# Decoder layer: last down products in parts, norms as multiply and add, 26 unread products left out

**Trace summary.** How to read it: one execution, slowest core, us unless ns; L and a number is a source line. 1 busy time by engine, 2 the same in 40 slices (tenths; PEclk the granted TensorE clock), 3 DMA queues, 4 the chain that set the end, 5 groups by cost and what they waited for, 6 DMA issues and landing times.

```text
span 892.1 us, 19002 instructions
## 1 busy us (share of the span) xinstructions
PE 781.0 (88%) x7674; PEld 626.6 (70%) x7674; DVE 569.2 (64%) x933; ACT 404.3 (45%) x617; POOL 425.7 (48%) x524
## 2 busy tenths in 40 slices
PE   5779668899998989999999999999989989779874
PEld 5556456677786777777777778777868777556664
DVE  1526246667777777777786767777766678475452
ACT  2224422554545545454555554555534454355320
POOL 3413542136455463636373745556462647214564
PEclk9779768999999999999999999999988999799997
DMA  8975537755746475765747475746466362350000
GB/s 186 149 135 96 71 54 98 101 90 81 108 68 109 60 109 77 107 84 90 103 69 106 67 108 75 113 64 111 62 94 85 54 115 37 65 56 3 13 13 25
DMA packets 72871, 73.80 MB, mean 83 GB/s; under 512 B 8208, under 2 KB 66384, under 8 KB 72784
## 3 DMA queue, kind: packets, MB, share of 16 engines
q1 hardware_dynamic: 71920, 71.53, 52.8%
q10 hardware_dynamic: 864, 1.05, 0.5%
HBM read 17.43 MB, written 4.19 MB: 24 GB/s over the span
## 4 chain that ended last, share of the span: by engine, by line
PE 65%; DVE 17%; POOL 8%; issue 3%; ACT 2%; DMA 2%; SPq 2%; POOLq 0%; DVEq 0%
PE general L409 17%; DVE row_max L697 10%; PE general L565 9%; PE summed L518 8%; PE general L575 6%; PE score L473 4%; PE logit L500 4%; PE score L486 4%; POOL rows L812 4%; PE score L475 4%; PE general L534 3%; PE score L477 2%; DMA stack_ks<-p_lo 2%; POOL probs L794 1%; DVE p_lo L680 1%
## 5 line engine op out<-in xcount | busy, mean ns | idle before, releaser
L697 DVE TENSOR_REDUCE row_max<-score 128x4 f32<-128x1024 f32 (+1 forms) x251 | 274.1, 1092 | 148.5 <-PE score L486 93.9
L635 ACT ACTIVATE probs<-logit 128x768 f32<-128x768 f32 (+1 forms) x250 | 228.9, 916 | 178.9 <-PE logit L500 177.1
L794 POOL TENSOR_SCALAR_AFFINE_SELECT probs<-probs 128x512 f32<-128x512 f32 x128 | 81.2, 640 | 142.9 <-ACT probs L635 142.6
L565 PE MATMUL general<-t_hi_x,gate_up 128*128 128x256 f32 x384 | 97.2, 292 | 2.4 <-DVE t_lo_x L671 2.1
L565 PE MATMUL general<-t_lo_x,gate_up 128*128 128x256 f32 x384 | 92.8, 281 | 0.0
L628 ACT COPY o_un<-summed 128x256 f32<-128x256 f32 x128 | 47.7, 373 | 76.2 <-PE summed L518 74.8
L565 PEld LDWEIGHTS general<-t_hi_x,gate_up 128*128 128x128 f32 x384 | 73.4, 191 | 4.3 <-DVE t_lo_x L671 2.3
L809 POOL TENSOR_SCALAR ve<-moments_s 128x2 f32<-128x2 f32 x16 | 3.8, 235 | 152.2 <-DVE moments_s L751 152.2
L565 PEld LDWEIGHTS general<-t_lo_x,gate_up 128*128 128x128 f32 x384 | 73.6, 192 | 0.0
L409 PE MATMUL general<-t_hi_x,w_hi 128*128 128x256 f32 x192 | 60.9, 317 | 13.1 <-POOL t_lo_x L779 11.7
L473 PE MATMUL score<-stack_kc,stack_qc 48*128 48x256 f32 x448 | 57.8, 337 | 12.8 <-DVE row_max L697 9.3
(11 more groups left out here) (130 smaller groups left out, 1966.6 us busy)
## 6 DMA issues: line engine op xcount, KB each, us to landing
stack_qs<-p_hi SPq DMA_DIRECT2D x66, 128.0 KB, 4.2
stack_ks<-p_hi SPq DMA_DIRECT2D x66, 128.0 KB, 4.2
stack_qc<-p_hi SPq DMA_DIRECT2D x60, 128.0 KB, 4.2
stack_kc<-p_hi SPq DMA_DIRECT2D x60, 128.0 KB, 4.1
stack_qs<-p_lo SPq DMA_DIRECT2D x34, 128.0 KB, 5.2
stack_ks<-p_lo SPq DMA_DIRECT2D x34, 128.0 KB, 5.3
landed_ctx<-ctxt_dram SPq DMA_DIRECT2D x16, 256.0 KB, 4.5
rows<-x_dram SPq DMA_DIRECT2D x16, 256.0 KB, 5.3
```

Source lines behind the costliest of these rows:

```text
L565: last = nc.tensor.matmul(two(bank)[:, c, :], gate_up[:, int(kind == "up"), k, h * P:(h + 1) * P], part[:, k, :], start=(k == 0 and part i ...
L635: nc.scalar.activation(probs[:, PAIR_AT[step], :, 0:width], sides[SIDE[step]][:, :, 0:width], ACT.Exp, scale=CROSS_SCALE if what == "c" el ...
L697: nc.vector.tensor_reduce(dst, src, AX, ALU.max, negate=True).then_inc(sem["row_max"], 1)
L794: nc.gpsimd.affine_select(out=blocks, in_=blocks, compare_op=ALU.is_ge, fill=0.0, base=0, pattern=[[0, 2], [0, 2], [1, P]], channel_multip ...
```

**Timings so far.**

- median of 3 runs: 892.62 us (890.35 to 896.49)
- the profiled execution: 893.86 us, its span 892.1 us
- TensorE busy (share): 781.0 us (88%)
- VectorE, ScalarE, GpSimd busy: 569.2, 404.3, 425.7 us
- mean granted clock of TensorE: 0.945
- chain that ended last, by engine: PE 65%, DVE 17%, POOL 8%

**Reference program.**

```python
x = layernorm(x + self_attention(x))           # (x - mean) / sqrt(var + 1e-5)
x = layernorm(x + cross_attention(x, ctx))
gate, up = x @ wg.T, x @ wu.T                  # 256 -> 768
x = layernorm(x + (silu(gate) * up) @ wd.T)    # 768 -> 256
```

**Patch.**

`FILLERS` is emptied, so the 26 products are gone. For the last two sequences (14 and 15) `down` becomes three steps `part`, one for each third of `hidden`, into a PSUM tensor that the exponentials no longer use, ordered half by half so that the norm's moments can begin with the first 128 tokens. The last third of the last sequence is split by ScalarE and VectorE (`low`) instead of GpSimd. In five norms (`APPLIED`) VectorE, not GpSimd, makes the normed rows (`apply`), and the last two stores go out in halves. All other norms on GpSimd are written as `x * rstd + shift` with `shift = -mean * rstd`, which adds two operations on 128x2 elements to each. Places of many steps are moved, by 0.1 to 5 units of the axis, and the steps of GpSimd and VectorE that follow `up`, `transpose` and `value` are put off differently. The tables of moved places are cut here.

```diff
-FILLERS = {-0.35: 10, 10.05: 4, 11.05: 4, 12.05: 4, 13.05: 4}
+FILLERS = {}
+TAIL = (SEQS - 2, SEQS - 1)
+LOWS = ((SEQS - 1, KK - 1),)
+APPLIED = (("s", 1), ("s", SEQS - 1), ("c", SEQS - 1), ("y", SEQS - 2), ("y", SEQS - 1))
+FILLED = {}
...
-LATER = {"act": {}, "dve": {"transpose": 0.62, "project": 0.62, "gate": 0.62, "up": 0.62, "value": 0.52, "maxima": 0.1}, "pool": {"up": 0.2, "split": 0.3, "transpose": 0.2}, "sp": {}}
+LATER = {"act": {}, "dve": {"transpose": 0.62, "project": 0.62, "gate": 0.62, "up": 0.62, "value": 0.62, "maxima": 0.1}, "pool": {"transpose": 0.3, "up": 0.3, "split": 0.3}, "sp": {}}
...
+                if kind == "part":
...
+                    for m in range(TT):
+                        tok = slice(m * P, (m + 1) * P)
+                        for k in (2 * i, 2 * i + 1):
+                            for part in (h_hi, h_lo):
+                                last = nc.tensor.matmul(sides[TAIL_SIDE[n]][:, m, 0:D], part[:, k, tok], down_w[:, k, :],
+                                                        start=(k == 0 and part is h_hi), stop=(k == HK - 1 and part is h_lo))
+                        if i == KK - 1 or m == TT - 1:
+                            last.then_inc(sem["parts"], 1)
...
+                if kind == "low":
...
+                    nc.scalar.activation(h_hi[:, 2 * i:2 * i + 2, :], mine[:], ACT.Identity).then_inc(sem["high"], 1)
...
+                if kind == "low":
...
+                    nc.vector.tensor_tensor(lo, mine[:], hi.bitcast(f32), ALU.subtract).then_inc(sem["hidden_late"], 1)
+                if kind == "apply":
...
+                    for m in range(TT):
+                        nc.vector.tensor_scalar(mine[:, m, :], mine[:, m, :], mo[:, m, 0:1], rstd[:, m:m + 1],
+                                                ALU.subtract, ALU.mult).then_inc(sem["applied"], 1)
+                if kind == "norm" and what == "y" and n in TAIL:
+                    mine = rows[n % ROWS]
+                    for m in range(TT):
+                        dve.wait_ge(sem["parts"], AFTER[("part", "", n, KK - 1), "parts"] - TT + 1 + m)
+                        settle(nc.vector.scalar_tensor_tensor(out=mine[:, m, :], in0=sides[TAIL_SIDE[n]][:, m, 0:D], scalar=0.5 * QSCALE ** 3,
+                                                              in1=mine[:, m, :], op0=ALU.mult, op1=ALU.add))
+                        settle(nc.vector.bn_stats(bn[:, m, :], mine[:, m, :]))
...
+                    if (what, n) in APPLIED:
+                        settle(nc.gpsimd.tensor_scalar(ve[:], mo[:, :, 1], EPS, None, ALU.add))
+                        nc.gpsimd.tensor_tensor(rstd[:], ve[:], half[:], ALU.pow).then_inc(sem["normed"], 1)
+                        continue
+                    nc.gpsimd.tensor_scalar(minus[:], mo[:, :, 0], -1.0, None, ALU.mult)
                     settle(nc.gpsimd.tensor_scalar(ve[:], mo[:, :, 1], EPS, None, ALU.add))
                     settle(nc.gpsimd.tensor_tensor(rstd[:], ve[:], half[:], ALU.pow))
+                    settle(nc.gpsimd.tensor_tensor(shift[:], minus[:], rstd[:], ALU.mult))
                     for m in range(TT):
-                        last = nc.gpsimd.tensor_scalar(mine[:, m, :], mine[:, m, :], mo[:, m, 0:1], rstd[:, m:m + 1], ALU.subtract, ALU.mult)
+                        last = nc.gpsimd.tensor_scalar(mine[:, m, :], mine[:, m, :], rstd[:, m:m + 1], shift[:, m:m + 1], ALU.mult, ALU.add)
```

More of the change, by code:

```diff
@@ L53, with stands @@
     ("normalise", "c", 0): ("c", 19.5), ("normalise", "c", 1): ("c", 20.51), ("turn", "c"): ("c", 21.4), ("output", "c"): ("c", 22.4),
[3 rows of a table removed]
[4 rows of a table added]
 }
 ELSEWHERE = {
[5 rows of a table removed]
[L65 to L68, removed]
[4 rows of a table removed]
-}
-LATER = {"act": {}, "dve": {"transpose": 0.62, "project": 0.62, "gate": 0.62, "up": 0.62, "value": 0.52, "maxima": 0.1}, "pool": {"up": 0.2, "split": 0.3, "transpose": 0.2}, "sp": {}}
[6 rows of a table added]
+    ("gate", "", 1): {0: 28.75, 1: 30.65, 2: 30.95, 12: 30.85, 13: 29.7, 14: 28.7, 15: 25.75},
+    ("up", "", 1): {0: 30.55, 12: 32.4, 13: 30.75, 14: 28.75, 15: 25.75}, ("gate", "", 2): {3: 33.4, 12: 32.6, 13: 31.7, 14: 29.7, 15: 25.8},
+    ("up", "", 2): {3: 33.9, 13: 31.75, 14: 29.75, 15: 25.85}, ("down", ""): {2: 35.7, 13: 32.9, 14: 30.9, 15: 25.9},
+    ("norm", "y"): {0: 36.6, 13: 32.95, 14: 33.0, 15: 28.85}, ("split", "ctx"): {0: -20, 1: -12.5, 12: -10.55, 14: -10.3, 15: -10.6},
[6 rows of a table added]
+    ("low", "", 2): {0: 27.4, 1: 26.8, 3: 28.9, 12: 27.9, 14: 27.4, 15: 26.9}, ("part", "", 0): {14: 30.4, 15: 27.0},
+    ("part", "", 1): {1: 29.9, 2: 30.9, 14: 30.55, 15: 27.1}, ("part", "", 2): {0: 31.7, 2: 31.8, 3: 31.7, 14: 30.6, 15: 27.2},
+}
+LATER = {"act": {}, "dve": {"transpose": 0.62, "project": 0.62, "gate": 0.62, "up": 0.62, "value": 0.62, "maxima": 0.1}, "pool": {"transpose": 0.3, "up": 0.3, "split": 0.3}, "sp": {}}
+def stands(place, n):
+    if place[0] == "low":
+        return (n, place[2]) in LOWS
+    if place[0] == "part":
+        return n in TAIL
+    if place[0] == "apply":
+        return (place[1], n) in APPLIED
+    return place[0] != "down" or n not in TAIL
 def schedule():
@@ L109, in schedule @@
             part = place[2] if len(place) == 3 else 0
+            if not stands(place, n):
+                continue
             put(t0 + ELSEWHERE.get(place, {}).get(n, offset), place[0], place[1], n, part)
@@ L173, in signals @@
         if what == "y":
-            out[f"stored{n % ROWS}"] = 16
+            out[f"stored{n % ROWS}"] = 32 if (what, n) in APPLIED else 16
         if what == "s":
@@ L178, in signals @@
         out["residual"] = 1
-    if kind == "up":
+    if kind == "up" and (n, i) not in LOWS:
         out["hidden"] = 1
+    if kind == "low":
+        out["high"] = out["hidden_late"] = 1
+    if kind == "part":
+        out["parts"] = 1 if i < KK - 1 else TT
+    if kind == "apply":
+        out["applied"] = TT
     if kind == "prepare":
@@ L190 @@
 NAMES = sorted({name for step in STEPS for name in signals(step)})
-RAISED_BY = {"made": "pe", "scores": "pe", "logits": "pe", "summed": "pe", "high": "act", "exps": "act", "unweighed": "act", "drained_act": "act",
-             "weight_high": "act", "drained": "dve", "row_max": "dve", "stats": "dve", "prepared": "dve", "prepared_later": "pool",
+RAISED_BY = {"made": "pe", "scores": "pe", "logits": "pe", "summed": "pe", "parts": "pe", "high": "act", "exps": "act", "unweighed": "act", "drained_act": "act",
+             "weight_high": "act", "drained": "dve", "row_max": "dve", "stats": "dve", "prepared": "dve", "hidden_late": "dve", "applied": "dve", "prepared_later": "pool",
              "masked": "pool", "split": "pool", "normed": "pool", "residual": "pool", "hidden": "pool", "ffn_made": "pool"}
@@ L235, with rounded, normal @@
         SIDE_USED[step] = next((other for other in reversed(SCORES) if SIDE[other] == SIDE[step]), None)
+def rounded(n, i):
+    if (n, i) in LOWS:
+        return "hidden_late", AFTER[("low", "", n, i), "hidden_late"]
+    return "hidden", AFTER[("up", "", n, i), "hidden"]
+def normal(what, n):
+    if (what, n) in APPLIED:
+        return "applied", AFTER[("apply", what, n, 0), "applied"]
+    return "normed", AFTER[("norm", what, n, 0), "normed"]
+TAIL_SIDE = {n: (SIDE[EXPS[-1]] + 1 + at) % 2 for at, n in enumerate(TAIL)}
+NORMS = [s for s in ORDERS["pool"] if s[0] == "norm"]
 def reduced(scores):
@@ L284, in decoder_layer @@
         moments = {w: sb("moments_" + w, [P, TT, 2]) for w in ("s", "c", "y")}
-        ve, rstd = (sb(name, [P, TT]) for name in ("ve", "rstd"))
+        minus, ve, rstd, shift = (sb(name, [P, TT]) for name in ("minus", "ve", "rstd", "shift"))
         general = stack.enter_context(nc.psum_tensor("general", [P, BANKS, 512], f32))
@@ L398, in _ @@
                 if (kind, what) == ("norm", "y"):
-                    sp.wait_ge(sem["normed"], AFTER[step, "normed"])
-                    sp.dma_start(token_rows(out, n), rows[n % ROWS][:]).then_inc(sem[f"stored{n % ROWS}"], 16)
+                    if (what, n) in APPLIED:
+                        for m in range(TT):
+                            sp.wait_ge(sem["applied"], AFTER[("apply", what, n, 0), "applied"] - TT + 1 + m)
+                            sp.dma_start(token_rows(out, n)[:, m, :], rows[n % ROWS][:, m, :]).then_inc(sem[f"stored{n % ROWS}"], 16)
+                    else:
+                        sp.wait_ge(sem["normed"], AFTER[step, "normed"])
+                        sp.dma_start(token_rows(out, n), rows[n % ROWS][:]).then_inc(sem[f"stored{n % ROWS}"], 16)
             for b in range(ROWS):
@@ L425, in _ @@
                         pe.wait_ge(sem[drained_by(held)], AFTER[held, drained_by(held)])
+                for _ in range(FILLED.get(step, 0)):
+                    nc.tensor.matmul(bank, w_hi[:, 0, 0, 0:P], w_hi2[:, 0:2 * SEQ], start=True, stop=True)
                 if kind == "transpose":
```

(55 more changed lines are left out.)

**Outcome.** New time over old: 0.968, so faster.

The kernel took 863.82 us (median of 4 runs, 862.0 to 866.17) against 891.54 us (now the median of four runs of the kernel before): a ratio of 0.968 (95% interval 0.9634 to 0.9727), 27.7 us less. The forecast was 882 us, between 872 and 892. The profiled execution took 862.82 us, its span 861.1 us.

What follows compares the result with a forecast made beforehand. TensorE was taken to set the time in the middle, and a chain of waits through single steps of one sequence in the last 60 us. The sum was 892.6 - 8.5 (end) - 2 (norms) = 882 us, between 872 and 892.

Steps and rivals of the forecast that it cites:

- the moved places: Places of steps: only in the slower case (chance 0.07), where they and the low clock cost 15 us more; no gain summed.
- the norms: GpSimd's norms in the middle: 0.5 us of added small operations each; between 8 us won and 6 lost, 2 us won taken.
- the best case of the forecast: Norms on GpSimd: multiply and add saves half, a norm gains 0.7 us, 8 us won over some twelve sequences.
- The end: Last 60 us, chain of waits through single steps of one sequence: shorter last two downs, split and row operations, 8.5 us won.
- The 26 products: About 10 us of TensorE, mostly where it would wait for transfers; 2 us may go without them, counted even with the clock.
- the clock that idling would cost: TensorE without the products: idling may hold its clock low for longer, counted as even with their 2 us gain.

**Why the prediction was right in direction and wrong in size.**

The change made the kernel 27.7 us faster (891.54 to 863.82 us), where 10.5 us were forecast (882 us). It has three causes of about equal size, as far as their intervals tell, not one. With the norms written as multiply and add alone, the kernel before took 880.87 us, 10.9 us less (7.4 to 14.4). With the moved places alone it took 879.33 us, 11.4 us less (5.5 to 17.3). With the parts, the last split and the five norms on VectorE taken out of the change again, it took 873.07 us, 9.3 us more. Two terms of the forecast's sum failed: the moved places, which it put at nothing, and the norms, which it put at 2 us.

- **The moved places: the term that was left out.** The forecast had them only as a way to lose time, and gave them nothing in the sum. They are worth 11.4 us alone. One of them was isolated: the norm of sequence 14 put behind the last split of sequence 13 on GpSimd, one number in a table, took 3.8 us off the kernel before (ratio 0.9951, 0.992 to 0.9981). It could have been read beforehand: in the trace the norm's 2.44 us of rows end just where that split begins, the split's input had been ready for 2.2 us, and the `down` waits for the split. With the norm behind it the step to this `down` was 2.1 us shorter. Which of the other places made the rest was not tried; the stretch from the first norm to the first `down` became 3.0 us shorter with the moved places alone (127.3 to 124.3 us).
- **The norms: the direction right, the size wrong.** The forecast weighed 0.5 us of small operations against a row operation that might fall by half, between 8 us won and 6 us lost, and took 2 us won. The row operation fell by more than half, from 1225 to 559 ns, and the small ones cost 0.23 and 0.20 us each, so that a norm with its rows is 0.8 us shorter: the best case of the forecast, which had no row to tell it. How it reaches TensorE the forecast did not say. The norm stood in GpSimd's queue ahead of the zeroing of masked probabilities, and TensorE sat idle 10 times, for 5.2 us, until such a mask was done; with the new norms alone that was once, for 1.6 us. From the `down` of sequence 0 to that of 9 this wait fell from 3.2 us to none, and the stretch became 3.4 us shorter. From the first norm to the first `down` it was 3.4 us as well, of which the cause is shown only in part.
- **The end: near in number, in part by luck.** The forecast was 8.5 us from one third of `down` behind the last split instead of all of it, a split and the last row operations off GpSimd, and the same for the sequence before. Putting the old end back cost 9.3 us. From GpSimd's last split to the end it was 12.5 us and is 8.3. But two thirds of `down`, not one, stood behind that split, and VectorE could begin after 1.95 us of matmuls, not 1.5. And the clock, which the forecast left out of the end, helped: with the old end put back the last two `down`s took 4.60 and 4.35 us at granted clocks of 0.63 and 0.67, where 24 such matmuls take 3.07 us at 1.00, and with the new end they ran at 1.00. That can be 2.8 us of the gain, an estimate. How much the parts, the split and the norms on VectorE each gave was not tried.
- **The 26 products: about even, as a sum.** The forecast let 2 us of gain stand against the clock that idling would cost. Put back into the change they made 861.77 us against 863.82, with overlapping intervals. The granted clock of the first 60 us was 0.86 with them and 0.77 without, so the clock does follow; but the first `down` began at 209.3 and 208.5 us. The DMA share of 0.95 in these 60 us speaks for transfers as what set the time there; no run shows it.
- **Whether the causes overlap is open.** The three add up to 31.6 us against 27.7, and the new norms, worth 10.9 us alone, are worth 4.6 us on top of the rest; but the intervals are too wide to tell these apart. In the traces the norms gave about the same either way: from the `down` of sequence 0 to that of 9, 431.2 to 427.8 us alone and 432.2 to 427.7 us on top of the rest; from the first norm to the first `down`, 127.3 to 123.9 us and 123.0 to 120.6 us. What came before the first norm, 83.7 to 89.4 us, differed by up to 4 us between executions of the same program.

**What to carry to other kernels.**

Where an engine does work for several others in one queue, look in the trace for what stands directly ahead of each operation that the busiest engine waits for. Shortening it or putting it behind can gain its length, but only as far as the operation behind it was ready: the norm that was moved took 3.6 us, the split behind it had been ready for 2.2 us, and the step became 2.1 us shorter. Give a moved step a price in the sum, for gain as for loss. Price an elementwise operation on GpSimd by its own row in the trace, operator pair and all; a form with two more small operations can be the shorter one. Before a difference between two traces is put down to a change, look at a stretch in which both programs are the same, and at the clock: here such a stretch differed by up to 4 us, and a `down` took 3.07 or 4.6 us by the clock alone.

**What the runs showed of the hardware.**

On GpSimd a `tensor_scalar` over 128x256 float32 elements with subtract and multiply took about 1225 ns, and with multiply and add about 559 ns, in the trace of every kernel of either form. What makes the difference was not tried: the operators, their order, or the tile of the first scalar (`moments` in the one form, `rstd` in the other). The Trainium skill, "GPSIMD Engine Reference", section 4.1 Engine selection, says that one-input operations on GpSimd run at roughly line rate. Both forms here have one input tile. VectorE took 410 ns for subtract and multiply on the same elements in the trace of the kernel after; GpSimd took a third more than that for multiply and add, and three times as long for subtract and multiply, so the rule does not hold for that form here.

TensorE's granted clock varied between executions where the program was the same: 0.74 and 1.00 in the same 20 us of two kernels, and the step in which they lie took 55.9 and 52.5 us. In the last `down` it was 0.50 to 0.67 in the five kernels that make it in one step (24 matmuls in 4.3 to 5.5 us), and 1.00 in the three that make it in parts.
